# Seven half-size products for the down projection of a fused adaLN block, with the four block sums of z on VectorE

## The chip, the cores and the metric

The kernel runs on one core of one Trainium2 chip. The metric is device time in microseconds of one execution. The engines are TensorE (PE in the profile, with its weight loads as PEld), VectorE (DVE), ScalarE (ACT), GpSimd (POOL) and SyncE (SP), which issues all DMAs.

## The reference

One transformer block on x of 2048 tokens by 512, in float32, with adaptive layer norm:

```python
mod = (_silu(c) @ wmod).reshape(1, 6, 1, -1)        # sa, ca, ga, sb, cb, gb; |ga|, |gb| at least 0.25
h = _layernorm(x) * (1 + ca) + sa
x = x + ga * lightning_attn(h)                      # 16 heads, chunks with decay, Wqkv, Wout
h = _layernorm(x) * (1 + cb) + sb
gate, up = h @ Wg.T, h @ Wu.T                       # Wg, Wu: [4096, 512], 4-bit codes x scales
z = gelu_tanh(gate) * up
x = x + gb * (z @ Wd.T)                             # Wd: [512, 4096], 4-bit codes x scales
```

## The kernel before

Attention takes roughly the first 283 us; the rest is the MLP, and the change is there. The MLP's hidden dimension of 4096 is split in 8 chunks (`NF`) of 512, the tokens in 4 tiles (`NT`) of 512. A **step** s is one half (`a` = 0 or 1, 256 hidden columns) of one chunk for one tile: 8 steps in a chunk (j = 0 to 7), 64 in all; an even and the following odd step make a tile. Every float32 value that is multiplied is split in a high and a low float16 part, and each product is three matmuls (hi x hi, hi x lo, lo x hi).

**Gate and up** (`product`, `gate_up`, L1274 to L1312): the 2x2 block product of a step is done with seven products of half size (Winograd's form of Strassen's scheme), each 12 matmuls of 128x256 columns, 84 in a step. Partial results are carried between PSUM banks: ACT copies bank 0 to 1 (`q_copied`, L666) and 1 to 2 (`v_copied`, L672), saves bank 3 and bank 2 to SBUF (`W_sb` L668, `V_sb` L676, semaphore `V_saved`), and DVE adds them back (L1031, L1033). The sums of token blocks and of weight blocks that the scheme needs are made beforehand.

**Gelu**: ACT squares the gate (L685), DVE forms gate(1/b + gate^2) (L1036), ACT takes the tanh (L689), DVE multiplies by the gate (L1040) and by up (L1043): z in `T[b]`, semaphore `z_done`. ACT casts z to its high part (L702), DVE makes the low part (L1051), both in `zhl`, semaphore `zlo_done`.

**Down** (`down`, L1286): plain. For each of the two 128-row groups b of the step's hidden columns and each of four token groups q, three matmuls of 128x512 into bank 4 + q: 24 in a step. They run one step late, behind the next step's `gate_up`. After the tile's second half DVE adds banks 4 to 7 to x (`accumulate`, L1005). The last chunk's rows are stored as soon as they are added.

**Weights**: 6 units in a chunk (`UNITS`: 4 of gate/up, 2 of down) are decoded during the chunk before. In steps j = 2 to 7 DVE decodes unit i = j - 2 into `wf` (`decode`, L863 to L869; down units also take gb into the scales, L863); POOL forms the weight sums of a gate/up unit (L393 to L396); ACT casts the high part (`unit_hi`, L596) and POOL subtracts for the low part (`unit_lo`, L432). PE's loop over chunks (two chunks in a turn) and, in each chunk, over tiles 1 to 3 are hardware loops.

Each engine runs its own list in the written order, and only semaphores tie them. That order is what each `chunk` function writes out.

Of the kernel before, what the change touches and what calls it, by code (L numbers as in the profile page):

```python
# [11 lines left out]
P = 128  # L12
# [33 lines left out]

A11, A22, A12, S1, S2, S3, S4 = range(BLK)
B11, B21, B22, T1, T2, T3, T4 = range(BLK)

GU_ELEMS = 2 * 2 * 2 * BLK * P  # L50
DN_ELEMS = 2 * 2 * D
W_HALF = GU_ELEMS + DN_ELEMS
# [7 lines left out]
GELU_A = 0.7978845608028654  # L60
GELU_B = 0.044715


def adaln_block_kernel(nc, x, wmod, cols, wqkv, bqkv, wout, bout, codes, scales, w0, out):
    with ExitStack() as ctx:
# [3 lines left out]
        def sem(name):  # L69
# [13 lines left out]
        wa = sb("wa", [P, 2 * W_HALF], F16)  # L83
        wqkv_hl = wa[:, 0:12288].rearrange("p (j s k n) -> p j s k n", j=3, s=2, k=KT)
        h1_hl = wa[:, 12288:16384].rearrange("p (s k t) -> p s k t", s=2, k=KT)
        ga_bc = wa[:, 16384:17408].bitcast(F32)
        bga = wa[:, 17408:18432].bitcast(F32)
        bias16 = wa[:, 16384:16384 + D]

        wb = sb("wb", [P, 2 * W_HALF], F16)  # L90
# [20 lines left out]
        T = [mask[:, j * D:(j + 1) * D] for j in range(2)]  # L111
        V_sb, W_sb = mask[:, 2 * D:3 * D], mask[:, 3 * D:4 * D]
        zhl = pr.bitcast(F16).rearrange("p (q b s n) -> p q b s n", q=2, b=2, s=2)

        qdec = sb("qdec", [P, KT * C])
        kdec = sb("kdec", [P, H])
        sdec, Sd, kv = (sb(n, [P, KT * HD]) for n in ("sdec", "Sd", "kv"))
        Sc = sb("Sc", [P, 2, KT * HD])

        kd = sb("kd", [P, D])  # L120
        att_hl = sb("att_hl", [P, 2, D], F16)
# [4 lines left out]
        qd_odd = sb("qd_odd", [P, KT * UT])  # L126
        qd = [v.rearrange("p (g t) -> p g t", g=KT) for v in (ht1_all[:, 2 * D:4 * D], qd_odd[:, :])]
# [4 lines left out]
        bv_bc = sb("bv_bc", [P, D])  # L132
# [69 lines left out]
        av_mm, ahi_done, alo_done, wo_mm = (sem(n) for n in ("av_mm", "ahi_done", "alo_done", "wo_mm"))  # L202
        wf_done, ws_done, whi_done, wlo_done = (sem(n) for n in ("wf_done", "ws_done", "whi_done", "wlo_done"))
        m1_mm, m3_mm, m4_mm, m5_mm, m6_mm, m7_mm, dn_mm = (
            sem(n) for n in ("m1_mm", "m3_mm", "m4_mm", "m5_mm", "m6_mm", "m7_mm", "dn_mm"))
        q_copied, v_copied, V_saved, W_saved, V_added, W_added = (
            sem(n) for n in ("q_copied", "v_copied", "V_saved", "W_saved", "V_added", "W_added"))
        sq_done, u_done, th_done, w_done, z_done, zhi_done, zlo_done, acc_done = (
            sem(n) for n in ("sq_done", "u_done", "th_done", "w_done", "z_done", "zhi_done", "zlo_done", "acc_done"))
# [28 lines left out]
        def gu_at(a, th, m, s_):  # L238

            return a * W_HALF + ((th * 2 + m) * 2 + s_) * BLK * P  # L240

        def dn_at(a, b, s_):

            return a * W_HALF + GU_ELEMS + (b * 2 + s_) * D

        def unit_part(w, i, part, s_):

            at = gu_at(part, i // 2, i % 2, s_) if i < GU else dn_at(i - GU, part, s_)
            return w[:, at:at + (BLK * P if i < GU else D)]

        def unit_f32(w, i, part):

            if i >= GU:
                return w[:, part * D:(part + 1) * D]
            return w.rearrange("p (j a n) -> p j a n", j=8, a=2)[:, 1:, part, :]

        def shaped(v, i):

            return v.rearrange("p (j n) -> p j n", j=BLK) if i < GU else v

        def pre_part(w, i, part):

            n = BLK * P if i < GU else D
            return w[:, part * n:(part + 1) * n]
# [8 lines left out]
        def _(sp):  # L273
# [64 lines left out]
            sp.dma_start(wa[:, W_HALF:W_HALF + GU_ELEMS], w0[:, GU_ELEMS:2 * GU_ELEMS]).then_inc(pre_back[1], 16)  # L338
# [12 lines left out]
        def _(pool):  # L351
# [45 lines left out]

            def pre_sums(i):
# [1005 lines left out]
```

## Time and profile before

| | us |
|---|---|
| median of 3 runs | 1212.6 (1212.0 to 1213.98) |
| the profiled execution | 1213.03 |
| its span, first to last instruction | 1211.2 |
| PE busy | 1181.2 |
| DVE busy | 921.0 |
| ACT busy | 593.6 |
| POOL busy | 340.5 |

The profile is one execution. The busy times are of each engine in the span; busy time of one engine lies beside that of the others. The last two steps and the stores follow PE's start of the last `gate_up`, at 1187.08 us of the span.

### The profile page before, as it was taken

The page shows a single profiled execution, that of the slowest core. Times are in us where ns is not written, and L with a number is a line of the kernel's source. Part 1 is how long each engine was busy: PE and PEld are TensorE (multiplying, and loading weights), DVE is VectorE, ACT ScalarE, POOL GpSimd, SP SyncE. Part 2 cuts the span into 40 slices and gives each one's busy share as a digit, 9 for nine tenths or more (in the row PEclk, how much of TensorE's full clock was granted, in tenths as well). Part 3 has the DMA queues.
Part 4 walks back from the last instruction along what each step waited for, and adds up shares of the span by engine and source line. Part 5 has one row for each costly group of instructions (what it writes and reads, how often), then busy time and mean ns, then how long its engine had stood idle before and what let it go on. Part 6 is the DMA issues. An engine that isn't in the chain of part 4 may idle for free.

```text
span 1211.2 us, 26699 instructions
## 1 busy us (share of the span) xinstructions
PE 1181.2 (98%) x10638; PEld 861.8 (71%) x10638; DVE 921.0 (76%) x1397; ACT 593.6 (49%) x1095; POOL 340.5 (28%) x395
## 2 busy tenths in 40 slices
PE   5799999999999999999999999999999999999998
PEld 4666667767777777777777777777777777777775
DVE  8978888777788578868866887688578857875555
ACT  7535565545455455444544554454445545544343
POOL 1322344433352035104410441243025203510000
PEclk9999999999999999999999999999999999999999
DMA  9400111131011011101110110011001101100001
GB/s 350 155 2 20 36 50 50 50 136 55 18 39 50 1 35 35 35 2 35 35 37 18 36 35 18 18 35 35 20 19 41 45 2 36 35 1 1 36 35 70
DMA packets 26201, 53.32 MB, mean 44 GB/s; under 512 B 2032, under 2 KB 4080, under 8 KB 25840
## 3 DMA queue, kind: packets, MB, share of 16 engines
q1 hardware_dynamic: 26096, 51.93, 12.8%
q8 instruction: 65, 1.06, 0.4%
q14 instruction: 40, 0.33, 0.1%
HBM read 44.06 MB, written 7.86 MB: 43 GB/s over the span
## 4 chain that ended last, share of the span: by engine, by line
PE 91%; DVE 6%; ACT 1%; issue 1%; POOL 0%; POOLq 0%; ACTq 0%
PE banks L1284 48%; PE banks L1097 13%; PE banks L1099 13%; PE banks L1098 13%; DVE mp L939 2%; PE banks L1221 1%; PE banks L1215 1%; PE banks L1089 1%; DVE wa L801 1%; PE banks L1203 0%; DVE stage L756 0%; PE banks L1084 0%; PE banks L1176 0%; DVE wb L827 0%; ACT banks L524 0%
## 5 line engine op out<-in xcount | busy, mean ns | idle before, releaser
L1284 PE MATMUL banks<-h,wa 128*128 (+1 forms) x2688 | 299.0, 273 | 0.2 <-DVE mp L1043 0.2
L1284 PE MATMUL banks<-h,wb 128*128 (+1 forms) x2688 | 298.7, 273 | 0.4 <-issue 0.4
L1284 PEld LDWEIGHTS banks<-h,wb 128*128 128x128 f16 x2688 | 262.6, 98 | 38.4 <-issue 1.4
L1284 PEld LDWEIGHTS banks<-h,wa 128*128 128x128 f16 x2688 | 262.7, 98 | 37.9 <-issue 0.7
L1031 DVE TENSOR_TENSOR banks<-banks,mp 128x512 f32<-128x512 f32 x64 | 44.7, 698 | 163.6 <-ACT mp L676 163.6
L1051 DVE TENSOR_TENSOR mp<-mp 128x512 f16<-128x512 f32 x128 | 152.7, 1219 | 3.3
L432 POOL TENSOR_TENSOR wb<-ht,wb 128x896 f16<-128x896 f32 (+1 forms) x48 | 85.1, 1794 | 137.7 <-ACT wb L596 137.7
L685 ACT ACTIVATE mp<-banks 128x512 f32<-128x512 f32 x128 | 70.9, 596 | 100.4 <-DVE banks L1033 100.4
L1036 DVE SCALAR_TENSOR_TENSOR mp<-mp,banks 128x512 f32<-128x512 f32 x128 | 82.3, 684 | 46.3 <-ACT mp L685 46.3
L393 POOL TENSOR_TENSOR ht<-ht 128x256 f32<-128x256 f32 x28 | 20.3, 726 | 304.9 <-DVE ht L869 304.9
L676 ACT COPY mp<-banks 128x512 f32<-128x512 f32 x64 | 37.5, 585 | 130.1 <-PE banks L1284 130.1
L702 ACT CAST mp<-mp 128x512 f16<-128x512 f32 x128 | 78.9, 617 | 41.7 <-DVE mp L1043 41.3
L432 POOL TENSOR_TENSOR wa<-ht,wa 128x896 f16<-128x896 f32 (+1 forms) x40 | 68.5, 1734 | 104.1 <-ACT wa L596 104.1
L1097 PE MATMUL banks<-wa 128*128 128x256 f16 (+1 forms) x320 | 95.5, 298 | 2.1 <-DVE wa L902 2.1
L1098 PE MATMUL banks<-wa,mp 128*128 128x512 f16 x256 | 97.1, 379 | 0.0
L1099 PE MATMUL banks<-wb,mp 128*128 128x512 f16 x256 | 97.1, 379 | 0.0
L1097 PE MATMUL banks<-wa,mp 128*128 128x512 f16 x256 | 97.1, 379 | 0.0
L1099 PE MATMUL banks<-wa,mp 128*128 128x512 f16 x256 | 97.1, 379 | 0.0
L1097 PE MATMUL banks<-wb,mp 128*128 128x512 f16 x256 | 97.1, 379 | 0.0
L1098 PE MATMUL banks<-wb,mp 128*128 128x512 f16 x256 | 97.1, 379 | 0.0
L1098 PE MATMUL banks<-wa 128*128 128x256 f16 (+1 forms) x320 | 95.4, 298 | 0.0
L1099 PE MATMUL banks<-wa 128*128 128x256 f16 (+1 forms) x320 | 95.3, 298 | 0.0
(164 smaller groups left out, 1822.2 us busy)
## 6 DMA issues: line engine op xcount, KB each, us to landing
stage<-codes SPq DMA_DIRECT2D x48, 256.0 KB
stage<-scales SPq DMA_DIRECT2D x48, 256.0 KB
h<-wmod SPq DMA_DIRECT2D x6, 1024.0 KB, 12.9
xs<-x SPq DMA_DIRECT2D x8, 512.0 KB, 13.0
out<-xs SPq DMA_DIRECT2D x16, 256.0 KB, 2.2
wa<-w SPq DMA_DIRECT2D x2, 1792.0 KB, 8.1
h<-wqkv SPq DMA_DIRECT2D x3, 1024.0 KB, 14.3
w<-wb SPq DMA_DIRECT2D x4, 448.0 KB, 3.1
```

Of the source, the lines that this page charges most:

```text
L432: TT(lo, unit_f32(wf, i, part), hi, ALU.subtract).then_inc(wlo_done, 1)
L676: nc.scalar.copy(V_sb, B[2]).then_inc(V_saved, 1)
L685: nc.scalar.activation(halves(T[b]), gate_of[b], ACT.Square, scale=1.0 / W_SCALE).then_inc(sq_done, 1)
L702: nc.scalar.copy(zhl[:, j % 2, b, 0, :].rearrange("p (q h u) -> p h q u", q=GC, h=2), T[b].rearrange("p (h q u) -> p h q u", h=2, q=GC)).t ...
L939: V.tensor_tensor(pr[:, :], low_banks, mask[:, :], ALU.mult).then_inc(pr_done, 1)
L1031: V.tensor_tensor(B[3], B[3], V_sb, ALU.add).then_inc(V_added, 1)
L1036: V.scalar_tensor_tensor(halves(T[b]), halves(T[b]), 1.0 / GELU_B, gate_of[b], ALU.add, ALU.mult).then_inc(u_done, 1)
L1051: V.tensor_tensor(zhl[:, j % 2, b, 1, :].rearrange("p (q h u) -> p h q u", q=GC, h=2), T[b].rearrange("p (h q u) -> p h q u", h=2, q=GC), ...
L1097: T_.matmul(out_, whi, mhi, start=start, stop=False)
L1098: T_.matmul(out_, whi, mlo, start=False, stop=False)
L1099: return T_.matmul(out_, wlo, mhi, start=False, stop=stop)
L1284: ins = T_.matmul(out_, w[ws], h[hs], start=start and m == 0 and th == 0 and k == 0, stop=False, skip_group_check=True)
```

## The change

**Down is now done with seven products too.** Per tile (both halves a), z is a 2x2 block matrix (`Z11`, `Z12`, `Z22`, four sums `ZS1` to `ZS4`) and so is the down weight (blocks of 256 output columns, sums `DT1` to `DT4`). `down` is one product of one half a: six matmuls of 128x256. 14 of them make a tile, 84 matmuls in place of 48. `down_begin` (behind the odd step's `gate_up`) does the last product of the tile before and the first of this one; `down_rest` (behind the next even step's) the other twelve. They carry partial results through banks 4 to 7: ACT copies 4 to 5, 5 to 6, and saves 6 to `V_sb` (`down_copies`).

**ACT**: the square and the tanh become one `Gelu_apprx_tanh`. The two casts of a unit (`unit_hi`) stand ahead of the two gelus, right behind the V copy, one step later than before. z's high part is three casts of 128x256 (`z_hi`) and, in the next step behind the second bank copy, one of 128x1024 for the four sums (`z_hi_sums`).

**DVE**: two of the three gelu passes go. It forms z's four sums (128x256 f32, `z_sums`), three low parts of 128x256 (`z_lo`) and one of 128x1024 (`z_lo_sums`). The four additions to x per tile become five (`add_x`): one of 128x1024, two 128x512 in the even step, two in the odd. The decode stands between the sums and the low parts.

**POOL** forms four sums of each down unit as well (`down_sums`), and a down unit has 1792 columns to split, not 1024.

PE's loop over chunks is written out; the loop over tiles in a chunk stays. Down weights have new places (`dn_blocks`: `hc`, `ht2`, `st`, `wa`), small tensors are merged to make room, and the out stores wait for all five additions of a tile.

```diff
+        zs = [ab[:, j * 2 * P:(j + 1) * 2 * P].rearrange("p (q h u) -> p h q u", q=2, h=2) for j in range(4)]
...
             def chunk(c, par, base=0, first=False, last=False):
...
-                    if 0 <= i < GU and not last:
+                    if i >= 0 and not last:
                         pool.wait_ge(wf_done, c * UNITS + (UNITS + i + 1))
-                        for ins in weight_sums(wf):
+                        for ins in (weight_sums(wf) if i < GU else down_sums(wf)):
+                            link(ins)
...
+            def z_hi_sums(s, a):
+                act.wait_ge(zs_done, s + 1)
+                nc.scalar.copy(z_blocks(a, 0, ZS1, BLK), ab[:, :]).then_inc(zhi_done, 1)
+            def z_hi(s, a):
+                act.wait_ge(z_done, s * 2 + 2)
+                for src, dst in z_pieces(a, 0):
+                    ins = nc.scalar.copy(dst, src)
+                ins.then_inc(zA_hi, 1)
+            def down_copies(t):
+                act.wait_ge(d_p1, t + 1)
+                nc.scalar.copy(B[5], B[4]).then_inc(dq_copied, 1)
+                act.wait_ge(d_q, t + 1)
+                nc.scalar.copy(B[6], B[5]).then_inc(dv_copied, 1)
+                act.wait_ge(d_v, t + 1)
+                nc.scalar.copy(V_sb, B[6]).then_inc(dv_saved, 1)
...
+                    if not (first and j == 0):
+                        z_hi_sums(s - 1, 1 - a)
                     act.wait_ge(m7_mm, s + 1)
                     nc.scalar.copy(V_sb, B[2]).then_inc(V_saved, 1)
+                    if unit:
+                        unit_hi(*unit, 0)
+                        unit_hi(*unit, 1)
...
-                        nc.scalar.activation(halves(T[b]), gate_of[b], ACT.Square,
-                                             scale=1.0 / W_SCALE).then_inc(sq_done, 1)
+                        nc.scalar.activation(halves(T[b]), gate_of[b], ACT.Gelu_apprx_tanh,
+                                             scale=1.0 / W_SCALE).then_inc(th_done, 1)
...
+            def z_sums(s, base, k, first):
+                V.tensor_tensor(s3, a11, a21, ALU.subtract)
+                link(V.tensor_tensor(s1, a21, a22, ALU.add), base, k + 1)
+                link(V.tensor_tensor(s2, s1, a11, ALU.subtract), base, k + 2)
+                V.tensor_tensor(s4, a12, s2, ALU.subtract).then_inc(zs_done, 1)
+            def z_lo_sums(s, a):
+                dve.wait_ge(zhi_done, s + 1)
+                V.tensor_tensor(z_blocks(a, 1, ZS1, BLK), ab[:, :], z_blocks(a, 0, ZS1, BLK),
+                                ALU.subtract).then_inc(zlo_done, 1)
...
+            def down_begin(t, par, last_par=None):
+                if last_par is not None:
+                    down(6, last_par, 1, Z22, DT4).then_inc(d_c21, 1)
+                    pe.wait_ge(x_c11, t)
+                pe.wait_ge(zlo_done, t * 2 + 1)
+                down(4, par, 0, Z11, D11, start=True)
+            def down_rest(t, par, begun=True):
+                pe.wait_ge(zlo_done, t * 2 + 2)
+                down(4, par, 1, Z11, D11).then_inc(d_p1, 1)
+                down(7, par, 0, ZS1, DT1, start=True)
+                down(7, par, 1, ZS1, DT1).then_inc(d_p5, 1)
+                pe.wait_ge(dq_copied, t + 1)
+                down(5, par, 0, ZS2, DT2)
...
-            with pe.Fori(0, (NF - 2) // 2) as cp:
-                chunk(cp * 2 + 1, 1)
-                chunk(cp * 2 + 2, 0)
-            chunk(NF - 1, 1)
-            down(NF * QUADS - 1, 1, 1, NF * NT - 1)
+            for c in range(1, NF):
+                chunk(c, c % 2)
+            down_rest(NF * NT - 1, 1)
+            down(6, 1, 1, Z22, DT4).then_inc(d_c21, 1)
```

How the instructions stand. First DVE in an odd step with a decode, in the looped chunks. Before (z passes, low parts, additions to x, decode; `mp` holds T and zhl, `ht` the unit, `stage` codes and scales):

```order
L1040 SCALAR_TENSOR_TENSOR mp<-mp,banks 128x512 [waits th_done]
L1043 SCALAR_TENSOR_TENSOR mp<-mp,banks 128x512 [waits w_done]
L1051 TENSOR_TENSOR mp<-mp 128x2x4x64 [waits zhi_done] x2
L1004 ISA
L1005 SCALAR_TENSOR_TENSOR xs<-banks,xs 128x512 [waits dn_mm]
...
L864 TENSOR_SCALAR ht<-stage 128x512 [waits wlo_done]
L865 TENSOR_SCALAR ht<-stage 128x512
...
L867 TENSOR_SCALAR ht<-ht 128x1024 [waits dve_chain]
...
L869 SCALAR_TENSOR_TENSOR ht<-ht,stage 128x1024 [waits dve_chain]
```

and of the change (`ab` the sums, `dec` the split z of odd steps):

```order
L1144 TENSOR_TENSOR ab<-mp 128x2x2x64 [waits zlo_done,z_done]
L1145 TENSOR_TENSOR ab<-mp 128x2x2x64
...
L1147 TENSOR_TENSOR ab<-mp,ab 128x2x2x64 [waits dve_chain]
L1189 ISA [waits in_unit1]
L981 TENSOR_SCALAR ht<-stage 128x512 [waits wlo_done]
...
L986 SCALAR_TENSOR_TENSOR ht<-ht,stage 128x1024 [waits dve_chain]
L1135 TENSOR_TENSOR dec<-mp,dec 128x2x2x64 [waits zA_hi]
L1135 TENSOR_TENSOR dec<-mp,dec 128x2x2x64 x2
L1125 SCALAR_TENSOR_TENSOR xs<-banks,xs 128x2x256 [waits d_c12]
L1125 SCALAR_TENSOR_TENSOR xs<-banks,xs 128x2x256 [waits d_c21]
L1153 TENSOR_TENSOR dec<-ab,dec 128x1024 [waits zhi_done]
```

The decode has moved ahead of z's low parts, and the last low part, which carries `zlo_done`, is the last of the step, behind two additions to x. Then PE behind the even step's gate/up. Before, `down` of the step before:

```order
L1284 MATMUL banks<-h,wb 128x256 [waits V_saved]
L1284 MATMUL banks<-h,wb 128x256 x11
L1097 MATMUL banks<-wb,mp 128x512 [waits acc_done,zlo_done,wlo_done]
L1098 MATMUL banks<-wb,mp 128x512
L1099 MATMUL banks<-wb,mp 128x512
```

and now `down_rest` (`hc`, `dec`: weights and z of half 1; `wb`, `mp`: of half 0):

```order
L1444 MATMUL banks<-h,wa 128x256 [waits V_saved]
L1444 MATMUL banks<-h,wa 128x256 x11
L1455 MATMUL banks<-hc,dec 128x256 [waits zlo_done]
L1455 MATMUL banks<-hc,dec 128x256 x5
L1455 MATMUL banks<-wb,mp 128x256 [waits x_w]
L1455 MATMUL banks<-wb,mp 128x256 x5
L1455 MATMUL banks<-hc,dec 128x256 x6
L1455 MATMUL banks<-wb,mp 128x256 [waits dq_copied]
L1455 MATMUL banks<-wb,mp 128x256 x5
```

The first product waits for the low part of the odd step, and the fourth for ACT's copy of the first one's bank.

## Rows read from the trace of the kernel before

**Rows 1.** The page: span, busy time by engine, granted clock in 40 slices

```profile
span 1211.2 us, 26699 instructions
PE 1181.2 (98%) x10638; PEld 861.8 (71%) x10638; DVE 921.0 (76%) x1397; ACT 593.6 (49%) x1095; POOL 340.5 (28%) x395
...
PEclk9999999999999999999999999999999999999999
```

**Rows 2.** Chain of waits in order of time, 540 to 640: start us, us, what

```profile
555.07 9.17 PE banks L1284 x84
...
569.42 9.17 PE banks L1284 x84
...
626.82 0.40 issue
```

**Rows 3.** Windows: one tile: us, then busy us by engine (instructions), PE clock, DMA share, GB/s

```profile
583.00:611.70 28.70, 28.70 (x218) 21.12 (x217) 25.55 (x34) 14.23 (x25) 11.55 (x10) 1.00 0.11 37
```

**Rows 4.** Groups of instructions, shapes apart: count | busy us, mean ns | idle

```profile
L1043 DVE SCALAR_TENSOR_TENSOR mp<-mp,banks 128x512 f32<-128x512 f32 x128 | 88.0, 687 | 4.4
L1005 DVE SCALAR_TENSOR_TENSOR xs<-banks,xs 128x512 f32<-128x512 f32 x128 | 79.3, 677 | 2.9 <-PE banks L1099 2.9
L1031 DVE TENSOR_TENSOR banks<-banks,mp 128x512 f32<-128x512 f32 x64 | 44.7, 698 | 163.6 <-ACT mp L676 163.6
L827 DVE TENSOR_TENSOR wb<-banks,wb 128x256 f16<-128x256 f32 x64 | 26.5, 417 | 12.1 <-ACT wb L582 12.0
...
L676 ACT COPY mp<-banks 128x512 f32<-128x512 f32 x64 | 37.5, 585 | 130.1 <-PE banks L1284 130.1
L596 ACT CAST wb<-ht 128x896 f16<-128x896 f32 x32 | 28.2, 928 | 0.0
L511 ACT ACT_TABLE_LOAD x1 | 1.3, 1283 | 0.7 <-PEq L1396 0.7
...
L393 POOL TENSOR_TENSOR ht<-ht 128x256 f32<-128x256 f32 x28 | 20.3, 726 | 304.9 <-DVE ht L869 304.9
L410 POOL TENSOR_TENSOR h<-h,wb 128x896 f16<-128x896 f32 x8 | 14.9, 1889 | 25.4 <-DVE wb L827 25.4
```

**Rows 5.** L1051 and L386 alone (ns min/median/max); timelines: start us, us, what

```profile
L1051 DVE TENSOR_TENSOR mp<-mp x128: 677/1120/2371, 299.8 to 1201.3; 128x512 f16<-128x512 f32 x128
...
L386 POOL TENSOR_TENSOR hc<-hc x16: 451/455/1431, 80.2 to 302.7; 128x128 f32<-128x128 f32 x16
...
552.91 4.18 POOL L432 TENSOR_TENSOR wb<-ht,wb 128x896 f16<-128x896 f32 x2 [5.96 <-ACT wb L596]
...
554.23 3.42 DVE L1051 TENSOR_TENSOR mp<-mp 128x512 f16<-128x512 f32 x2
...
288.44 1.36 DVE L869 SCALAR_TENSOR_TENSOR ht<-ht,stage 128x1024 f32<-128x1024 f16 x1
288.68 1.43 POOL L386 TENSOR_TENSOR hc<-hc 128x128 f32<-128x128 f32 x1
```

**Rows 6.** Timeline of a step from 569.25

```profile
569.25 6.50 PE L1284 MATMUL banks<-h,wa 128*128 x58
...
572.15 0.41 DVE L864 TENSOR_SCALAR ht<-stage 128x512 int32<-128x512 int32 x1
572.49 0.41 DVE L865 TENSOR_SCALAR ht<-stage 128x512 int32<-128x512 int32 x1
572.93 0.70 DVE L867 TENSOR_SCALAR ht<-ht 128x1024 int32<-128x1024 int32 x1
...
573.66 1.23 DVE L869 SCALAR_TENSOR_TENSOR ht<-ht,stage 128x1024 f32<-128x1024 f16 x1
...
576.00 0.59 ACT L676 COPY mp<-banks 128x512 f32<-128x512 f32 x1 [2.05 <-PE banks L1284]
```

**Rows 7.** Timeline of the end

```profile
1204.86 2.63 DVE L1005 SCALAR_TENSOR_TENSOR xs<-banks,xs 128x512 f32<-128x512 f32 x4 [2.88 <-PE banks L1099]
...
1205.58 2.27 SPq L346 DMA_DIRECT2D out<-xs  x4
```

More of the change, by code:

```diff
@@ L438, in slot @@
                     pre_sums(pre)
+                if n == NCH - 2:
+                    pool.wait_ge(wf_done, GU + 1)
+                    for ins in down_sums(wf):
+                        chained(ins)
                 if not odd and 0 < pre <= GU:
@@ L633, in slot @@
                     act.wait_ge(v_mm, NCH)
-                    unit_hi(0, GU, wa)
+                    for part in range(2):
+                        unit_hi(0, GU, 0, part)
                 if n < NCH - 1:
@@ L662, in chunk @@
                     s = c * QUADS + j
-                    i = j - 2
-                    start = first and j == 0
+                    t = c * NT + j // 2
+                    a = j % 2
+                    unit = None
+                    if j > 2 and not last:
+                        unit = (c + 1, j - 3, 1 - par)
+                    elif j == 0 and not first:
+                        unit = (c, UNITS - 1, par)
                     act.wait_ge(m1_mm, s + 1)
@@ L679, in chunk @@
                             act.wait_ge(W_added, s + 1)
+                            if not (first and j == 0):
+                                act.wait_ge(zlo_done, s)
                         else:
@@ L709, in _ @@
             chunk(NF - 1, 1, last=True)
+            z_hi_sums(NF * QUADS - 1, 1)
+            act.wait_ge(x_c12, NF * NT - 1)
+            act.wait_ge(x_c21, NF * NT - 1)
+            for _ in down_copies(NF * NT - 1):
+                pass
         @block.vector
@@ L1045, in chunk @@
[L1045 to L1054 removed]
+                    if a == 0 and earlier:
+                        dve.wait_ge(d_c11, t + 1)
+                        add_x(row, (0,), 0, B[4], x_c11)
+                        dve.wait_ge(dv_saved, t + 1)
+                        dve.wait_ge(x_w, t + 1)
+                        add_x(row, (1,), 1, V_sb, x_v)
@@ L1055, in chunk @@
+                    z_lo(s, a)
+                    if a == 1 and earlier:
+                        dve.wait_ge(d_c12, t + 1)
+                        add_x(row, (0,), 1, B[5], x_c12)
+                        dve.wait_ge(d_c21, t + 1)
+                        add_x(row, (1,), 0, B[6], x_c21)
+                    z_lo_sums(s, a)
                 return k
```

371 lines of the change are left out of this document (230 added, 141 removed).

## Prediction

> **What bounds the kernel now.** I read the page first, then the chain of waits, then the stretch of the MLP, and last single steps. The page [rows 1] shows TensorE (PE) busy for 98% of the span and its granted clock at 9 tenths or more in every slice: the upper of its two levels (2.4 GHz). In the chain of waits the gate/up groups of 84 matmuls start 14.35 us apart, and one takes 9.17 us [rows 2], so 0.1092 us per matmul of 256 columns. The 24 down matmuls of 512 columns take the other 5.18 us, 0.216 us each. A tile (two steps) is thus 28.70 us; the window view gives PE 28.70 of 28.70 us in a tile, VectorE (DVE) 25.55, ScalarE (ACT) 14.23, GpSimd (POOL) 11.55 [rows 3]. PE never waits here, so fewer columns are worth having, but DVE is the next engine, and from now on what decides is when each DVE result is due.
>
> **Columns.** A tile's down work goes from 48 matmuls of 512 columns (10.36 us) to 84 of 256 (84 x 0.1092 = 9.17 us): 1.19 us less, and 27.52 us a tile. 32 tiles give **-38.1 us**. Weight loads are as many as matmuls and the form is that of gate/up, so its price holds.
>
> **What DVE and ACT get.** Per step two STT passes of 0.69 us over the gate go (and one stays for z), and on ACT the square and the tanh become one gelu, priced as a 512-element pass, 0.585 us [rows 4]. DVE gets four sums and three small low parts of 128x256 and one low part of 128x1024. No row shows a 128x256 DVE operation with both inputs in SBUF. Bounds: half of 0.677 us, the shortest 128x512 one [rows 5], so 0.34; and 0.417, the 128x256 one with a PSUM input, f16 out [rows 4]. I take 0.417, because the fixed part does not halve; results follow each other 0.34 us apart where independent and about 0.45 where chained (as the decode's start-to-start times in [rows 6]). The 1024-element low part is taken as the 1.23 us of 128x1024.
>
> **A resource that DVE and POOL share.** The low-part subtraction L1051 has SBUF operands only. It takes 0.677 us at best and 2.371 at worst [rows 5]. At 552.91 POOL runs two 896-element operations, one of which takes 1.89 us when little is beside it [rows 4], yet the pair takes 4.18; DVE's pair that starts at 554.23 takes 3.42, and ends 0.56 us after POOL's. So one waits for the other's whole instruction, and they take turns. It holds for POOL's small f32 operations too: L386 at 288.68 took 1.43 us beside DVE's L869 [rows 5]. DVE operations that read PSUM are not slowed: the z pass beside the same POOL work keeps its 0.69 us. The Trainium skill's "SBUF — State Buffer" (SBUF: two separate sides) has the rule: DVE with two SBUF inputs and GpSimd reading SBUF hold a shared port pair exclusively for a full instruction. It speaks against this change, which puts eight such operations in each DVE step; the trace agrees with it (2.371 us against 0.677).
>
> **The step that is late.** Take an odd step of a chunk in which a unit is decoded (j = 3, 5, 7). Time 0 is PE's first gate/up matmul; in the step at 569.25 the V copy starts at 576.00, so 6.75 [rows 6]. Then:
> - ACT: copy to 7.33; the two unit casts, now ahead of the gelus, 0.84 apart: first done 8.17; gelus 8.92 to 9.52 and 9.43 to 10.03.
> - POOL: the two unit low parts 8.24 to 12.02.
> - DVE: V and W additions (0.70 each) to 8.76, z to 10.24 and 10.85. The first sum wants to start at 10.88, waits for POOL and ends 12.30; the four sums end 13.54, not 12.5. Decode (0.34 + 0.45 + 0.73, then 1.23) 13.46 to 16.21. Now POOL begins its four sums of the new unit, 0.73 us each, and takes turns with DVE's three low parts, which end 18.28, not 17.2. Two x additions (0.68, 0.60 apart [rows 4]) end 19.48, and the 1024-element low part waits for POOL's last sum and ends **20.75**.
> - PE: the first product of the next even step's down part needs that low part. It is reached at 9.17 + 1.31 (the odd step's two down products) + 9.17 = **19.65**. PE waits 1.15 us with wake-up.
>
> That is not all. The next step's V addition stands behind the low part on DVE: V, W, the two gelus and then ACT's copy of the first down product end 2.97 us after it, at 23.72, while PE wants that copy after three products, at 20.80 + 1.97 = 22.77. PE waits 0.95 more. Together 2.1 us. In the last odd step (j = 7) the decode has one more 128x512 pass (0.60 spaced) and the unit's 1024-element part is longer: 2.7 us. Seven chunks decode: 7 x (2.1 + 2.1 + 2.7) = **+48.3 us**. Odd steps without decoding have over 2 us to spare (no POOL work, no decode: their low part is through by about 17.4) and even steps have their low part due only a whole gate/up later, so neither waits. The chain is linear: each tenth of a microsecond on it is 2.1 us in total.
>
> **The ends.** After the last gate/up PE must wait, in the time of the step above, from 10.48 for z's sums, low parts, two x additions and the long low part, about 15.95: 5.5 us. Then the last four stores can only issue after the last x addition. Now their issues take 2.27 us from 1205.58 and end 0.36 us after the last addition (1204.86 + 2.63) [rows 7]; 2.27 - 0.36 = 1.9 us later. Sum **+7.4 us**. PE's outer loop written out saves its turns: the chain shows one as 0.40 us at 626.82 [rows 2], with what follows some 0.5, twice: **-1.0 us**. At the start the gelu's table must be loaded: 1.28 us as the load of [rows 4], while the shorter gelu chain gives back a tanh and two STT passes, 2.0, less 0.4 that PE waits for z at the head of the third step: **-0.3**. The Trainium skill's "ScalarE: Activation LUTs" (What ACT_TABLE_LOAD costs) adds a drain of 1.38 us to that load; by it the sum would be 1.4 us higher, once. The waits for the decoded unit and the moved buffers are covered, as POOL is through with a unit before the next cast asks.
>
> **Sum.** -38.1 + 48.3 + 7.4 - 1.0 - 0.3 = +16.3 us on the profiled execution's 1213.0 (span 1211.2 and 1.8 around it), 1229.3; that execution is 0.4 us above the median of the runs shown, so **1229 us**. Bounds of the unknown prices: with 0.34 us per 128x256 operation the chain's seven are together 0.5 us shorter, 21 x 0.5 = 10 us less, 1219; with 0.05 us more per hand-over between engines, of which the chain has twelve, 0.6 x 21 = 13 more, 1242.
>
> **Rivals.**
> - *The change is faster because POOL's work does not hold DVE up* where I put it. Then the low part ends near 18.2, before 19.65, and PE would want its copy 0.4 us later than it comes: no wait in 14 tiles, up to 0.8 in the 7 with the down unit: 1229 - 48.3 + 5 = 1186 us. For: none of the operations that overlap is in the trace before in this shape. Against: [rows 5]. Chance 0.08.
> - *Only a part of the hold-up comes* (for one, POOL's sums start before DVE's low parts and are through sooner, or DVE runs its three low parts in a row). The point that decides is 0.8 us: if the low part ends 0.8 us earlier than 20.75 on the mean, the 21 waits are 32 us and the kernel equals the one before; with 1.3 us less, 1202. Chance of faster by this 0.17, of within 0.2% 0.07.
> - *DVE becomes the bound in even steps as well*, each hand-over longer than taken: 1245 and more. DVE had 25.55 of 28.70 us, waits inside it counted. Chance 0.08.
> - *The gain in columns is not there*, since 256 columns cost more than half of 512: that is in the sum (0.218 against 0.216 us per pair). A clock that falls with PE's pauses is a variant of the slower end; the clock digits [rows 1] stay at 9 or more through the attention part, where PE pauses too: 0.02.
> - The forecast, PE held in 21 tiles: 0.58.
>
> **How the numbers follow.** Slower by over 0.2% is 0.58 + 0.08 + 0.02 = 0.68; within 0.2% (2.4 us, about what a measurement of this kernel can tell from no change) 0.07; faster 0.08 + 0.17 = 0.25. The forecast's own range is 1217 to 1242. For 8 in 10 the range goes down to 1203, into the partial case, and up to 1243; the no-hold case and the far end are left out.
>
> **What would show it.** In the profile after: a PE matmul group of 128x256 at a tile of 27.5 us in tiles without decode and 29.6 to 30.2 in the 21 others; PE waiting at the down products for DVE's 128x1024 subtraction (about 30 us in all with the tail) and for ACT's bank copy (about 20); DVE's 128x256 sums with a mean well over 0.42 us and a maximum near 1.4; POOL's 0.73 us sums near 0.85. It is wrong if PE is busy over 98% again, if the long low part ends by 19.6 us of its step, or if PE waits for something else, such as z at the head of a gate/up, which has only 0.2 us to spare.

## The result and the profile after

The changed kernel takes 1230.52 us (median of 4 runs, 1228.3 to 1230.85), the kernel before 1213.29 us beside it (4 runs, 1212.0 to 1214.5): ratio 1.0138, 95% interval 1.0121 to 1.0156. It is slower by 1.4%, where 1229 us was forecast. The profiled execution has a span of 1228.5 us against 1211.2.

The page of the changed kernel, against [rows 1]:

```profile
span 1228.5 us, 29276 instructions
PE 1153.0 (94%) x11792; PEld 972.0 (79%) x11792; DVE 975.4 (79%) x1557; ACT 631.8 (51%) x1193; POOL 422.0 (34%) x475
...
PE   5899999999999999999999999999999999999996
...
PEclk9999999999999999999999999999999999999999
...
PE 57%; DVE 26%; ACT 9%; issue 6%; POOL 0%; ACTq 0%; DVEq 0%; POOLq 0%
```

PE is busy for 94% where it was 98%, and 28 us less in sum. DVE and ACT now hold a third of the chain that ends last. Two lines say what PE waits for in the MLP (the waits of PE: what it waited for, us in total, times, longest):

```profile
PE banks L1455 <- DVE dec L1153: 28.3, 22, 5.2
PE banks L1455 <- ACT banks L751: 14.2, 21, 0.7
```

L1455 is a down matmul, L1153 the 128x1024 low part of z's sums, L751 ACT's copy of bank 4 to 5. 21 is the number of odd steps with a decode, and the 22nd wait is the end of the kernel. The distance of ACT's first bank copy (bank 0 to 1) from one even step to the next gives the length of a tile: 27.51 us without a decode, and 29.50, 29.50 and 30.20 us in the three of a chunk with one, against 28.70 before [rows 3].

One such odd step follows, by DVE's timeline (start us, us, what; bracket: idle before and who ended it). PE's first gate/up matmul of the step is at 704.61. Counted from there, as the prediction does, the first sum runs from 10.86 to 12.26 and the long low part ends at 20.73; the prediction gave 10.88, 12.30 and 20.75:

```profile
714.15 1.29 DVE L1175 SCALAR_TENSOR_TENSOR mp<-mp,banks 128x512 f32<-128x512 f32 x2 [0.78 <-ACT mp L797]
715.47 1.40 DVE L1144 TENSOR_TENSOR ab<-mp 128x256 f32<-128x256 f32 x1
716.80 0.41 DVE L1145 TENSOR_TENSOR ab<-mp 128x256 f32<-128x256 f32 x1
...
718.05 0.42 DVE L981 TENSOR_SCALAR ht<-stage 128x512 int32<-128x512 int32 x1
...
719.56 1.22 DVE L986 SCALAR_TENSOR_TENSOR ht<-ht,stage 128x1024 f32<-128x1024 f16 x1
720.71 2.15 DVE L1135 TENSOR_TENSOR dec<-mp,dec 128x256 f16<-128x256 f32 x3
722.78 1.27 DVE L1125 SCALAR_TENSOR_TENSOR xs<-banks,xs 128x512 f32<-128x512 f32 x2
723.98 1.36 DVE L1153 TENSOR_TENSOR dec<-ab,dec 128x1024 f16<-128x1024 f32 x1
725.26 0.69 DVE L1170 TENSOR_TENSOR banks<-banks,mp 128x512 f32<-128x512 f32 x1
```

After z (L1175) DVE never pauses until the V addition L1170. The first sum L1144 takes 1.40 us, its three fellows 0.41 to 0.43. PE's side of the same place:

```profile
725.39 0.83 PE L1455 MATMUL banks<-hc,dec 128*128 128x256 f16 x6 [0.97 <-DVE dec L1153]
726.06 0.82 PE L1455 MATMUL banks<-wb,mp 128*128 128x256 f16 x6
726.71 0.82 PE L1455 MATMUL banks<-hc,dec 128*128 128x256 f16 x6
728.21 0.83 PE L1455 MATMUL banks<-wb,mp 128*128 128x256 f16 x6 [0.68 <-ACT banks L751]
728.87 0.82 PE L1455 MATMUL banks<-hc,dec 128*128 128x256 f16 x6
```

Products follow each other 0.655 us apart when nothing holds them: from 725.39 to 726.71 that is so. From 726.71 to 728.21 it is 1.50, so 0.85 us lost; the bracket says 0.68, since a matmul's modelled end lies 0.17 us behind the next one's start. For the same reason the 0.97 is 1.15 us. Together they are 2.0 us, and that is by how much the tile is longer than one without a decode.

The groups by line, of 320 to 1150 us (busy us, mean ns of one, idle before), against [rows 4] and [rows 5]:

```profile
L797 ACT ACTIVATE mp<-banks 128x512 f32<-128x512 f32 x112 | 62.0, 596 | 31.1 <-DVE banks L1172 31.1
...
L1144 DVE TENSOR_TENSOR ab<-mp 128x256 f32<-128x256 f32 x56 | 47.8, 853 | 1.9
...
L1135 DVE TENSOR_TENSOR dec<-mp,dec 128x256 f16<-128x256 f32 x84 | 52.8, 682 | 0.0
...
L1153 DVE TENSOR_TENSOR dec<-ab,dec 128x1024 f16<-128x1024 f32 x28 | 37.0, 1320 | 10.8 <-ACT dec L739 10.8
...
L1145 DVE TENSOR_TENSOR ab<-mp 128x256 f32<-128x256 f32 x56 | 29.9, 533 | 0.0
...
L433 POOL TENSOR_TENSOR ht<-ht 128x256 f32<-128x256 f32 x28 | 29.1, 1039 | 0.0
...
L1146 DVE TENSOR_TENSOR ab<-ab,mp 128x256 f32<-128x256 f32 x57 | 24.2, 425 | 2.0
```

DVE's four sums have one form (128x256) and means of 853, 533, 425 and 425 ns. The first two can meet POOL's low parts, the others come when POOL is through. The three low parts of the odd step (L1135) have a mean of 682 ns. POOL's second sum L433, which meets them, has 1039 ns, where such a sum took 0.73 us before [rows 4].

The end of the kernel, first by PE's timeline, then by windows (from and to, us, then busy us by engine with instructions, PE's granted clock, DMA share, GB/s):

```profile
1206.82 0.82 PE L1455 MATMUL banks<-wb,mp 128*128 128x256 f16 x6
1212.81 1.33 PE L1455 MATMUL banks<-hc,dec 128*128 128x256 f16 x6 [5.17 <-DVE dec L1153]
...
1222.34 0.82 PE L1455 MATMUL banks<-hc,dec 128*128 128x256 f16 x6
...
1206.00:1212.80 6.80, 1.63 (x15) 1.22 (x13) 6.23 (x12) 3.02 (x6) 0.00 (x0) 1.00 0.04 15
1212.80:1216.40 3.60, 3.60 (x18) 2.54 (x19) 0.00 (x0) 0.57 (x1) 0.00 (x0) 0.53 0.72 269
1216.40:1223.00 6.60, 6.60 (x62) 5.80 (x60) 3.30 (x4) 1.16 (x2) 0.00 (x0) 1.00 0.00 0
```

By the starts PE waits 1212.81 - 1206.82 - 0.655 = 5.34 us (the bracket says 5.17, as above), and then the granted clock is 0.53 for 3.6 us: about half of full speed, so 1.2 GHz. The first and the last of the 13 products that are left start 9.53 us apart, not 12 x 0.655 = 7.86: 1.7 us more. From PE's end at 1223.16 to the end of the span it is 5.3 us, against 4.4 before.

At the start of the MLP, PE's timeline has two waits in the third step:

```profile
306.96 2.78 PE L1444 MATMUL banks<-h,wa 128*128 128x256 f16 x24 [1.39 <-DVE mp L1175]
...
310.54 5.63 PE L1444 MATMUL banks<-h,wa 128*128 128x256 f16 x50 [0.80 <-ACT banks L771]
```

### The profile page after: what moved, and what is told of

Same layout as the page of the kernel before. It is cut to its first block, busy times and chain, and to the rows that moved or that the text cites. A ratio compares the mean times of both kernels' runs of the same rounds, so it can differ in the third digit from the quotient of the medians.

```text
span 1228.5 us, 29276 instructions
## 1 busy us (share of the span) xinstructions
PE 1153.0 (94%) x11792; PEld 972.0 (79%) x11792; DVE 975.4 (79%) x1557; ACT 631.8 (51%) x1193; POOL 422.0 (34%) x475
## 3 DMA queue, kind: packets, MB, share of 16 engines
HBM read 44.06 MB, written 7.86 MB: 42 GB/s over the span
## 4 chain that ended last, share of the span: by engine, by line
PE 57%; DVE 26%; ACT 9%; issue 6%; POOL 0%; ACTq 0%; DVEq 0%; POOLq 0%
PE banks L1444 23%; PE banks L1455 19%; PE banks L1257 4%; PE banks L1259 3%; PE banks L1258 3%; DVE dec L1135 3%; DVE dec L1153 2%; ACT mp L797 2%; DVE xs L1125 2%; DVE mp L1153 2%; DVE mp L1056 2%; DVE ht L986 2%; ACT mp L739 2%; DVE mp L1175 1%; PE banks L1375 1%
## 5 line engine op out<-in xcount | busy, mean ns | idle before, releaser
L1175 DVE SCALAR_TENSOR_TENSOR mp<-mp,banks 128x512 f32<-128x512 f32 x128 | 82.2, 684 | 45.0 <-ACT mp L797 45.0
L1455 PE MATMUL banks<-hc,dec 128*128 128x256 f16 x672 | 92.8, 275 | 16.0 <-DVE dec L1153 16.0
L1125 DVE SCALAR_TENSOR_TENSOR xs<-banks,xs 128x512 f32<-128x512 f32 (+1 forms) x128 | 101.2, 814 | 7.1 <-PE banks L1455 7.1
L1455 PE MATMUL banks<-ht,dec 128*128 128x256 f16 x480 | 91.8, 273 | 12.3 <-DVE dec L1153 12.3
L1455 PE MATMUL banks<-wa,mp 128*128 128x256 f16 x672 | 91.8, 273 | 8.1 <-ACT banks L751 8.1
L1455 PE MATMUL banks<-wb,mp 128*128 128x256 f16 x672 | 92.4, 274 | 6.1 <-ACT banks L751 6.1
L1153 DVE TENSOR_TENSOR mp<-ab,mp 128x1024 f16<-128x1024 f32 x32 | 39.2, 1225 | 66.7 <-ACT mp L739 66.7
L1455 PEld LDWEIGHTS banks<-hc,dec 128*128 128x128 f16 x672 | 65.4, 98 | 26.6 <-DVE dec L1153 18.8
L1135 DVE TENSOR_TENSOR mp<-mp 128x256 f16<-128x256 f32 x96 | 64.3, 722 | 22.6 <-ACT mp L745 22.6
L1455 PEld LDWEIGHTS banks<-wa,mp 128*128 128x128 f16 x672 | 64.8, 98 | 19.0 <-ACT banks L751 11.4
L1455 PEld LDWEIGHTS banks<-wb,mp 128*128 128x128 f16 x672 | 65.4, 98 | 16.4 <-ACT banks L751 8.6
L480 POOL TENSOR_TENSOR wb<-ht,wb 128x896 f16<-128x896 f32 x32 | 59.7, 1888 | 47.1 <-ACT wb L668 47.1
```

The lines of the kernel that those rows point to most:

```text
L480: TT(lo, unit_f32(wf, part), hi, ALU.subtract).then_inc(wlo_done, 1)
L1125: V.scalar_tensor_tensor(out_, src, 1.0 / (W_SCALE * MLP_SCALE), out_, ALU.mult, ALU.add).then_inc(done, 1)
L1135: V.tensor_tensor(lo, src, hi, ALU.subtract)
L1153: V.tensor_tensor(z_blocks(a, 1, ZS1, BLK), ab[:, :], z_blocks(a, 0, ZS1, BLK), ALU.subtract).then_inc(zlo_done, 1)
L1175: V.scalar_tensor_tensor(halves(T[b]), halves(T[b]), MLP_SCALE / W_SCALE, up_of[b], ALU.mult, ALU.mult).then_inc(z_done, 1)
L1455: ins = T_.matmul(out_, z, w, start=start and q == 0 and k == 0, stop=False, skip_group_check=True)
```

## The experiments

Each was timed beside the kernel before. In all of them the tiles without a decode stay at 27.5 us. "The three tiles" are the three of a chunk with a decode, in their order; they are the same in every looped chunk, but for the chunks next to a turn of a hardware loop. Ratios are to the kernel before, and the range behind one is its 95% interval.

### POOL's side of the hold-up

**e1_lo_small**: POOL's low parts of the decoded units are computed on a sliver of their columns.

```diff
+                        lo, f, hi = (v[:, :, 0:1 if small else P] for v in (lo, unit_f32(wf, part), hi))
+                        TT(lo, f, hi, ALU.subtract).then_inc(wlo_done, 1)
```

> Left out: in the looped chunks POOL's low parts of a decoded unit cover 1 column of 128 (gate/up) or 8 columns (down), so they take about 0.2 us, not 1.9 and 2.1. Theory (DVE and POOL hold the same SBUF path in turns, and the odd step's long low part is due at 19.65): DVE's first sum of z no longer waits for POOL, the low part ends 1.0 us earlier, and the 18 tiles of six chunks go from 29.5 and 30.2 to 28.6 and 29.2, 18 us less: 1212 to 1213. Rival (DVE is late by its own amount of work, POOL does not matter): no change, 1230. The four sums of a unit on POOL stay, so POOL's rows there stay near 0.78.

Measured: 1214.02 us, ratio 1.0018 (1.0008 to 1.0029); the three tiles 28.53, 28.54 and 29.12 us. One of POOL's low parts shrinks from 1.89 to 0.23 us. The first sum of z, which had a mean of 853 ns, has 527, and the second 434 where it had 533. Each of the 18 tiles is 1.0 to 1.1 us shorter; the three of the first chunk, where the low parts were left whole, stay as they were. That is the price of this half of the hold-up, and it brings the kernel to within 0.2% of the one before.

**e2_sums_small**: POOL's four sums of a unit are computed on 8 columns each; the rest of them is left out.

```diff
-                        for ins in (weight_sums(wf) if i < GU else down_sums(wf)):
+                        for ins in (weight_sums(wf, 8) if i < GU else down_sums(wf, 8)):
```

> Left out: in the MLP steps POOL's four sums of a decoded unit cover 8 columns of 256. Theory: DVE's three low parts of 128x256 and the long one no longer take turns with them; tiles with a decode in the odd step go from 29.5 and 30.2 to 28.4 and 29.1, 25 us less in all: 1205. DVE's L1135 in odd steps falls from 0.68 to about 0.42 us. Rival (DVE's own work): no change, 1230.

Measured: 1207.09 us, ratio 0.9955 (0.9941 to 0.9969); tiles 28.3, 28.3 and 29.0 us. The wait for DVE's low part is left in 6 places, the one for ACT's copy stays in all 21 (14.6 us). DVE's own instructions became shorter, as expected: the three low parts have 419 ns where they had 682, the 128x1024 one 1213 where it had 1320.

```profile
L1135 DVE TENSOR_TENSOR dec<-mp,dec 128x256 f16<-128x256 f32 x87 | 31.8, 419 | 0.0
```

**e5_both_small**: both edits together, so the work that either leaves out is left out.

> Left out: both at once, POOL's low parts of a unit on 1 or 8 columns in the looped chunks, POOL's four sums of a unit on 8 columns in all MLP steps. Theory: DVE meets POOL nowhere in 18 tiles; the long low part is in time and the copy too: tiles 27.5, 27.5 and 28.0 (the decode of a down unit has one pass more), the three of the first chunk 28.4 to 29.1; 41 us less than the change: 1189 to 1190. Rival (a part of the lateness is DVE's own work, or the two gains are the same microsecond): 1200 or more.

Measured: 1195.28 us, ratio 0.9867 (0.9851 to 0.9884); tiles 27.51, 27.51 and 27.92 us. So POOL's two jobs account for all but 0.4 of the 6.7 us that the three tiles of a looped chunk lose. The median is over 5 us above the expectation, and the trace has them in two places. The two pairs of tiles around the turns of ACT's and DVE's hardware loops, with hardly a wait left to take a turn in, take 57.67 and 57.31 us in place of 55.43; that it is the turns was not tried in this kernel. And ACT's first bank copy of the MLP comes at 285.16 us, where it comes at 283.64 in the changed kernel: attention, which no edit touches, took 1.5 us longer in this execution. Chunk 0, with its low parts left whole, is as expected (28.3, 28.3 and 29.0 us).

Shorter work on POOL also hands its results to ACT sooner, so the three runs change two things at once. What ties them to the hold-up are the lengths of DVE's own instructions, which no edit touched.

### The order on ACT and DVE

**e3_copy_first**: in even steps ACT copies bank 4 to 5 ahead of the two gelus. The letters are h the casts of the unit, g and G the gelus, q, v, V the three copies.

```diff
-                    if unit:
-                        unit_hi(*unit, 0)
-                        unit_hi(*unit, 1)
+                    for p in ("hqgGvV" if a == 0 else "hgG"):
+                        parts[p]()
```

> One order changed: in even steps ACT copies bank 4 to 5 ahead of the two gelus, not behind them. Theory (a second wait hangs behind the first: V addition, gelus, then the copy that the fourth down product needs): PE's waits for ACT's copy (20 us in all) go, those for the low part (about 28 with the tail) stay; tiles 28.6 and 29.3, 20 us less: 1210. Rival (both waits are one delay, and what is taken from the second comes back at the first or at z): 1228 to 1231.

Measured: 1212.1 us, ratio 1.0003 (0.9993 to 1.0012); tiles 28.65, 28.65 and 29.35 us. PE's waits for the copy are gone, those for the low part stay: 28.1 us in 22 places. So the second of the two waits comes from the order on ACT alone.

**e4_zlo_first**: in odd steps DVE makes z's three low parts ahead of the decode.

```diff
+                    if a == 1:
+                        z_lo(s, a)
                     if i >= 0 and not last:
```

> One order changed: in odd steps DVE makes the three low parts of 128x256 ahead of the decode, not behind it. Simple view (the three low parts no longer meet POOL's sums, so the long low part ends 1 us earlier): 1208 or so. Fuller view, worked out queue by queue: the decode ends 1 us later, POOL's sums of that unit too, and in the next even step ACT's casts of that unit, which stand ahead of the gelus, wait for those sums; the copy for the fourth down product comes later than before. PE waits little for the low part but about 58 us for the copy: tiles 30.4 and 31.1, 18 us more: 1248.

Measured: 1249.45 us, ratio 1.0305 (1.0286 to 1.0325); tiles 30.41, 30.4 and 31.09 us. This is the edit that looks best on paper, as it makes the late result early. The decode is later by it, so POOL's sums are, so ACT's two casts are; and behind these casts stand the gelus and the copy. PE's wait for the copy is 52.9 us in 21 places, longest 2.5. The profiled execution, of 1254.47 us, is the slowest of the four (the others 1247.96 to 1249.83): in it the granted clock fell to half at 619, 653 and 711 us, around three of these waits, and those tiles are longer by 1.4 to 1.6 us each.

**e6_cast_late_zlo**: that order on DVE, and on ACT in even steps copy, gelus, second copy, and only then the casts ("qgGvhV").

> Orders changed only, all work kept: e4's DVE order (three low parts ahead of the decode in odd steps), and in even steps ACT takes the copy of bank 4 first, then the two gelus, the copy of bank 5, and only then the unit's two casts. Theory: what made e4 slow was the casts' wait for POOL's sums; without it e4's order gains: tiles 28.2, 28.6 and 27.8 in place of 29.5, 29.5 and 30.2, 34 us less: 1196. Rival (the order of ACT's queue is not what made e4 slow): 1230 or more.

Measured: 1206.59 us, ratio 0.9953 (0.9935 to 0.997); tiles 28.67, 29.05 and 27.82 us. PE's waits for the copy of bank 4 are gone, so it was the casts ahead of it that made e4 slow. But PE now waits 16.7 us in 15 places for z itself, at the head of a gate/up, which the expectation did not have.

**e7_best**: e6, and DVE's 128x1024 low part ahead of two of the x additions, one addition ahead of the decode.

```diff
+                    z_lo_sums(s, a)
                     if a == 1 and earlier:
                         dve.wait_ge(d_c12, t + 1)
```

> As e6, and besides: in odd steps the long low part ahead of the two additions to x (c12, c21), and in even steps the addition c11 ahead of the decode. All work kept. Theory: the long low part no longer stands behind 1.2 us of additions: tiles 27.9, 28.5, 27.5; 40 us less than the change, less about 2 for the turns of ACT's and DVE's loops over chunks, now uncovered: 1190 to 1193. Rival (DVE is full, so that the order does not matter): 1200 or more. It would be below both kernels, 1213 and 1230.

Measured: 1200.91 us, ratio 0.9903 (0.9882 to 0.9925); tiles 28.27, 28.84 and 27.51 us. 13.6 us of waits for z are left in 15 places. What comes ahead of one of them in e7's timeline:

```profile
694.61 2.68 DVE L1149 TENSOR_TENSOR mp<-mp 128x256 f16<-128x256 f32 x3
...
695.24 0.90 POOL L433 TENSOR_TENSOR ht<-ht 128x256 f32<-128x256 f32 x1
...
697.21 0.59 ACT L785 COPY mp<-banks 128x512 f32<-128x512 f32 x1 [1.09 <-PE banks L1462]
697.22 1.74 DVE L1167 TENSOR_TENSOR mp<-ab,mp 128x1024 f16<-128x1024 f32 x1
...
698.89 0.68 DVE L1184 TENSOR_TENSOR banks<-banks,mp 128x512 f32<-128x512 f32 x1
...
701.67 1.09 PE L1462 MATMUL banks<-h,wb 128*128 x8 [0.56 <-DVE mp L1189]
```

The even step's low parts (L1149) now fall beside POOL's sums, as the odd step's did: 2.68 us for three. The 128x1024 one is longer by 0.5 us as well and ends at 698.96, while the V copy was there at 697.80. So the V addition, z, and the next gate/up are late. The hold-up was moved, not removed. That this is the whole of it was read from the trace alone, not tried.

**e9_best_loops**: e7 with ACT's and DVE's loops over chunks written out.

```diff
-            with act.Fori(0, (NF - 2) // 2) as cp:
...
+            for c in range(1, NF):
+                chunk(c, c % 2, last=(c == NF - 1))
```

> As e7, with ACT's and DVE's loops over chunks written out too. In the change's trace ACT is 1.5 us late with its first copy at two places, the turns of its loop, which lies beside PE's wait there and costs nothing. In e7 nothing covers it: written out, e9 is 1 to 2 us below e7. Rival: written-out lists cost something at the fetch of instructions, and e9 equals e7 or is above it.

Measured: 1199.11 us, ratio 0.9894 (0.9876 to 0.9911). That is 1.8 below e7, but the intervals of the two overlap; the tiles are what shows it. The two pairs of tiles around a turn go from 30.4 + 27.03 us to 28.92 + 27.51: 1.0 us each.

### Two waits in a row

**e12_split**: a semaphore of its own for the three small low parts; PE's first down product waits for that, and only the second for the 128x1024 part.

```diff
-                    V.tensor_tensor(lo, src, hi, ALU.subtract)
+                    ins = V.tensor_tensor(lo, src, hi, ALU.subtract)
+                ins.then_inc(zA_lo, 1)
...
-                pe.wait_ge(zlo_done, t * 2 + 2)
+                pe.wait_ge(zA_lo, t * 2 + 2)
                 down(4, par, 1, Z11, D11).then_inc(d_p1, 1)
...
+                pe.wait_ge(zlo_done, t * 2 + 2)
                 down(7, par, 0, ZS1, DT1, start=True)
```

> The changed kernel with one more semaphore: the last of VectorE's three 128x256 low parts of z counts it, and TensorE's first down product (whose left operand is the block that those three make) waits for it, where it waited for the 128x1024 low part of the sums; the second down product waits for that one. Nothing else moves. Simple view: TensorE's wait at the first down product ends at 16.74 us after the odd step's start of the trace instead of 19.22 us, the product runs 0.65 us ahead of the second one's wait, each of 22 tiles loses 0.65 us less, and the median is 1216. My theory: the copy of the bank that the third down product waits for stands behind ScalarE's two gelus, and these behind VectorE's addition, which starts where the 128x1024 operation ends; that copy still ends at 22.03 us, so what TensorE gains ahead of it, it waits there: first wait 0.45 us, copy wait 1.6 us, the same sum of 2.1 us, tiles still 29.50, 29.50 and 30.20 us, and 1230 us (1 less at most, from the last tile).

Measured: 1229.41 us, ratio 1.0141 (1.0118 to 1.0164); tiles 29.50, 29.50 and 30.20 us, each as in the changed kernel. Its timeline:

```profile
724.64 1.35 DVE L1154 TENSOR_TENSOR dec<-ab,dec 128x1024 f16<-128x1024 f32 x1
724.92 0.82 PE L1456 MATMUL banks<-hc,dec 128*128 128x256 f16 x6
...
726.15 0.81 PE L1456 MATMUL banks<-wb,mp 128*128 128x256 f16 x6 [0.40 <-DVE dec L1154]
...
728.21 0.60 ACT L751 COPY banks<-banks 128x512 f32<-128x512 f32 x1
728.87 0.83 PE L1456 MATMUL banks<-wb,mp 128*128 128x256 f16 x6 [1.25 <-ACT banks L751]
```

The first product runs without a wait and the second with 0.40 in place of the 0.97 of the changed kernel, and the copy's wait grows from 0.68 to 1.25: just what was gained.

**e14_copy_split**: e3 and e12 together.

> The extra semaphore of e12_split and ScalarE's copy ahead of the gelus of e3_copy_first together. My theory says that neither wait can be had alone at its full worth: e12 gives 0 and e3 gave 18.4 us. Together they give both: the copy then starts right behind the two casts at 19.95 us and ends at 20.53 us, TensorE's first two down blocks end at about 20.5 us, and of the 2.1 us only the 0.45 us is left in which the second product waits for the 128x1024 low part. Tiles 28.0, 28.0 and 28.65 us where e3 had 28.65, 28.65 and 29.35 us, and a median of 1197 us (1195 to 1199), below e3 by more than e3 was below the changed kernel less 4 us. Rival (the gains do not add, as with e12): 1212 as e3.

Measured: 1198.94 us (1198.7 to 1199.57), ratio 0.9893 (0.9872 to 0.9915); tiles 28.07, 28.07 and 28.77 us. Its timeline:

```profile
710.58 0.82 PE L1470 MATMUL banks<-wb,mp 128*128 128x256 f16 x6 [0.40 <-DVE dec L1168]
...
711.07 0.58 ACT L751 COPY banks<-banks 128x512 f32<-128x512 f32 x1
711.23 0.82 PE L1470 MATMUL banks<-hc,dec 128*128 128x256 f16 x6
...
711.89 0.82 PE L1470 MATMUL banks<-wb,mp 128*128 128x256 f16 x6
```

The copy is through at 711.65, ahead of the product at 711.89 that wants it. e12 alone gave 1.1 us by the medians (nothing in the tiles), e3 alone 18.4, both together 31.6. With e9 and e15 this is the fastest kernel that still does all of the work: 1.1% below the one before and, by 1198.94 to 1230.52 us, 2.6% below the change. It was 2 us above the 1197 expected, as 0.56 and not 0.45 us per tile is left.

**e15_copy_split_loops**: e14 with ACT's and DVE's loops written out.

> e14_copy_split with ScalarE's and VectorE's outer loops written out as well. A turn of these loops makes ScalarE's first copy of a chunk about 1.5 us late. In the changed kernel the wait behind it took that in; with 0.45 us left of that wait it can't, so I expect the two turns to cost 1 us each in e14 and nothing here: 1195 us, 2 below e14. If the turns stay covered, the two agree within 0.3 us.

Measured: 1199.54 us, ratio 0.9896 (0.9874 to 0.9918): nothing, where 2 us were expected. In e14 the two tiles at a turn are 29.54 and 27.30 us, in e15 28.07 and 28.77, the same 56.84 in sum. The turn is one of ACT's chain, not of PE's: it delays one step by 1.5 us, and every wait that the next 30 us hold for something else takes that in again. In e14 the tile behind the turn still has 1.26 us of them; in e7 it had none, and so each turn cost 1.0.

### PE's loop

**e10_peloop**: the changed kernel with PE's chunks in a hardware loop again.

```diff
-            for c in range(1, NF):
-                chunk(c, c % 2)
+            with pe.Fori(0, (NF - 2) // 2) as cp:
+                chunk(cp * 2 + 1, 1)
+                chunk(cp * 2 + 2, 0)
+            chunk(NF - 1, 1)
```

> The changed kernel with TensorE's chunks 1 to 8 in a hardware loop again, two chunks a turn. It prices the term of -1.0 us that my sum had for TensorE's loop written out. Theory A (the term is real): each of TensorE's loop turns comes back at about 0.5 us beside its own work, and the median is 1231 to 1232. Theory B (the term is covered): in the changed kernel each turn of ScalarE's loop makes one tile 1.5 us late and the next one as much shorter, because the second one has a wait of 2.1 to 2.8 us in it that takes the delay in; a turn of TensorE's of 0.5 us in the same place goes into the same wait, the two tiles still make 59.7 us together, and the median is 1230.5 within 0.5 us. I expect B. In either case all other tiles stay at 29.50, 29.50, 30.20 and 27.51 us.

Measured: 1232.72 us (1231.27 to 1235.64), ratio 1.0173 (1.0145 to 1.0202). By the medians it is 2.2 us slower, with intervals that overlap, and by the spans 3.6. The tiles at the turns are 33.44 + 28.36 = 61.80 and 31.50 + 29.37 = 60.87 us, against 59.70: 3.3 us more. So theory B, the expected one, fell. The first step after the turn, in e10's timelines, and its clock in the windows view:

```profile
625.45 4.05 POOL L484 TENSOR_TENSOR wb<-ht,wb 128x1024 f16<-128x1024 f32 x3 [3.84 <-ACT wb L671]
...
630.23 10.89 PE L1444 MATMUL banks<-h,wb 128*128 128x256 f16 x84 [2.50 <-POOL wb L484]
...
630.20:633.40 3.20, 3.17 (x15) 2.26 (x16) 3.10 (x7) 0.39 (x1) 0.00 (x0) 0.50 0.03 8
```

PE is idle for 2.50 us (1.83 at the other turn), where the kernel before has 0.40 [rows 2]. The name in the bracket is not the cause: POOL is through at 629.50 and PE starts 0.73 us later, and in the changed kernel PE starts that same product at once at 627.89, while POOL is still at this work. Part of the 3.3 us is the clock: behind this wait it was at 0.50 for 3.2 us, and the 84 matmuls took 10.89 us, not 9.33, so 1.6 us of the first pair's 2.1. Behind the other turn's wait they took 9.34, and that pair is 1.2 us longer. Without the clock the turns cost 0.5 and 1.2 us; the two runs whose mean clock is that of the changed kernel (0.995) took 1231.27 and 1231.50 us, which is what theory A has. The term for the loop is thus real, and a fall of the clock can come on top. Why a turn of this loop takes six times the old one was not settled; the body has more matmuls, and no run varied that.

## Why the prediction was right, and where it was not

By its own terms (spans: 1228.5 - 1211.2 = +17.3 us; forecast +16.3):

| term | forecast | measured | from |
|---|---|---|---|
| columns | -38.1 | -38.1 | 32 x (28.70 - 27.51) |
| waits in 21 tiles | +48.3 | +46.7 | 7 x (1.99 + 1.99 + 2.69) |
| end | +7.4 | +7.9 | 5.3 waiting, 1.7 at the lower clock, 0.9 for the stores |
| PE's loop | -1.0 | -0.8 | the tiles at the turns before, over 28.70 |
| start | -0.3 | +1.6 | what is left of the 17.3 |

The total came within 1.0 us of the forecast, and in part by luck: the waits were 1.6 us less than taken, the start 1.9 us more, and in the end two misses of opposite sign cancel.

- **Columns**: right; no price of the halved form was off.
- **The late step**: right in mechanism and size. The 128x1024 low part was put at 20.75 us of the step and ends there within 0.1; the wait of 1.15 us and then 0.95 measure 1.15 and 0.85. e1, e2 and e5 show that POOL is what makes DVE late, and e3 that the second wait is ACT's order. The rule in the Trainium skill's "SBUF — State Buffer" (SBUF: two separate sides), that the two engines hold a shared port pair for a full instruction, fits all three: with POOL's instructions short, DVE's chain is short, though nothing of DVE's own was changed (low parts of 419 ns in e2 against 682). That the two engines hold each other up, instruction by instruction, is shown; that they meet at this port pair and nowhere else is not separated by any run.
- **Taking turns**: the first sum was given 1.42 us and took 1.40 here. POOL's sums have means of 0.78, 1.04, 0.78 and 0.76 us, together 0.84 as forecast.
- **The two waits were simply added**, as 1.15 + 0.95, as if each could be had alone. The second ends at a time of its own, set through DVE's V addition and the gelus, so what is saved at the first (e12) returns at the second. The sum was right; what an edit of it is worth could not be read from it.
- **"Each tenth of a microsecond on the chain is 2.1 us in total"** held between e14's expectation and result (0.11 us a tile, 2 us) but not for e6 and e7, where the chain hands over to z at the head of a gate/up, the place whose spare 0.2 us the prediction named last. These two expectations were 8 to 11 us too low for it.
- **End**: the wait was 5.3 of 5.5 us, the stores 0.9 of 1.9. The slower clock behind the wait, 1.7 us, was not in the sum, but the stores had been put 1.0 us too high and the wait 0.2, so the end as a whole is off by 0.5 only. The clock had been set aside with the remark that the digits of the clock stay at 9 where PE pauses. But a digit stands for 30 us and does not show 3.6: in the kernel before, whose digits are all 9, the clock was at 0.52 from 58.90 to 62.40.
- **Start**: the third step waits 1.39 us for z where 0.4 was taken, and 0.80 for a bank copy, where nothing was; these 1.8 us are about the miss. The kernel before waits 0.22 and 0.17 us in the second step and nothing in the third. What makes z late in the third step was not tried. In the second step DVE's V addition starts at 304.18, 1.69 us behind the copy it needs, right behind two low parts (L1153, L924) that stand ahead of it.
- **Partial hold-up** was put as the rival, equal to before if the low part were 0.8 us sooner. e1 is that case: 1.0 us a tile sooner in 18 of the 21 tiles, ratio 1.0018.

The table load, which the sum had at its full 1.28 us, has that length but cost nothing here:

```profile
290.06 1.28 ACT L797 ACT_TABLE_LOAD   x1
...
291.96 0.69 DVE L1172 TENSOR_TENSOR banks<-banks,mp 128x512 f32<-128x512 f32 x1
...
292.69 1.08 ACT L797 ACTIVATE mp<-banks 128x512 f32<-128x512 f32 x2 [1.35 <-DVE banks L1172]
```

The load ends at 291.34, DVE's W addition only at 292.65, and the gelu starts 0.04 us behind that. Whether anything follows the load, such as the drain that the prediction named, can't be told here, as 1.35 us of waiting for DVE lie over it.

## What to carry to other kernels

When a change fills an engine that stands beside the bound one, write down one step of each engine with the times of its hand-overs and see which result comes after its due time: the busy shares (79% and 51% here) don't tell. Before moving a late result forward, follow what is moved back by it through all engines (e4: the best-looking order was the worst), and look for a second wait close behind the first that has an end of its own: such a pair has to be attacked at both (e12 and e3 against e14). A semaphore that stands for several results can be split where its first user needs only one of them, but that gave nothing in the tiles as long as the second wait stood behind it (e12).

## What the hardware showed besides

- A pause of PE of 5.34 us was followed by 3.6 us at a granted clock of 0.53, which made its cost a third more than its length. In e3 the same pause had 6.8 us at 0.50 (1192.6 to 1199.4), the first 2.5 of them in the pause itself. In e10 a wait of 2.50 us was followed by 3.2 us at 0.50, and in e4 the clock fell at 3 of 21 waits of 2.4 to 2.5 us. In a tile with waits of 1.15 and 0.85 us (704.61 to 734.11) it stayed at 1.00.
- A turn of ACT's hardware loop makes its first copy 1.5 us late. A turn of PE's took 0.40 us before, and 2.50 and 1.83 us in the changed kernel with that loop put back (e10).
- An idle time ends in the profile with the releaser that came last, even where it was long done (e10): the time between its end and the start tells it, 0.73 us there against 0.05 from L1153's end at 725.34 to PE's start at 725.39.
